# Images laid out by block of columns in DRAM, and 32 shifted rows written by ScalarE and VectorE

**Trace summary.** How to read it: one execution, slowest core, us unless ns; L and a number is a source line. 1 busy time by engine, 2 the same in 40 slices (tenths; PEclk the granted TensorE clock), 3 DMA queues, 4 the chain that set the end, 5 groups by cost and what they waited for, 6 DMA issues and landing times. The chain is left out here.

```text
span 10259.4 us, 200868 instructions
## 1 busy us (share of the span) xinstructions
PE 9390.4 (92%) x67960; PEld 8690.5 (85%) x67960; DVE 7324.6 (71%) x17379; ACT 3122.6 (30%) x3443; POOL 4792.9 (47%) x4443
## 2 busy tenths in 40 slices
PE   6999688888999899997999989977499999999989
PEld 5999555557999899997999989977499999999954
DVE  7777233336888688887888868766588888888844
ACT  2333133332235400443225500366433333323300
POOL 3555033334555455664555545555355454545500
PEclk9999599998999999998999999988799999999999
DMA  6552199995545555897765565699678787877779
GB/s 197 171 170 104 26 206 215 212 215 157 172 131 179 163 179 172 194 251 161 177 140 172 172 168 184 175 243 243 155 126 135 125 135 128 133 131 128 132 258 357
DMA packets 1488154, 1767.82 MB, mean 172 GB/s; under 512 B 839738, under 2 KB 1381760, under 8 KB 1419392
## 3 DMA queue, kind: packets, MB, share of 16 engines
q1 hardware_dynamic: 1487584, 1760.68, 70.7%
HBM read 845.92 MB, written 578.81 MB: 139 GB/s over the span
## 5 line engine op out<-in xcount | busy, mean ns | idle before, releaser
L260 PE MATMUL du_sum<-du_high,sw_down_high 96*96 96x256 f32 x6132 | 1080.3, 285 | 64.3 <-DVE du_high L307 37.9
L260 PE MATMUL du_sum<-du_low,sw_down_high 96*96 96x256 f32 x6132 | 1115.4, 290 | 0.2
L716 POOL TENSOR_TENSOR rl_wide<-rl_wide,rl_state 96x512 f32<-96x512 f32 x510 | 827.9, 1646 | 553.1 <-ACT rl_state L630 430.0
L260 PE MATMUL du_sum<-du_high,sw_down_low 96*96 96x256 f32 x6132 | 1072.9, 283 | 0.0
L1757 PE MATMUL gf_four<-gf_full_high,l_w_hid_full_high 128*128 128x256 f32 x3072 | 884.5, 288 | 66.1 <-DMA gf_left<-gf_full_high 45.2
L260 PEld LDWEIGHTS du_sum<-du_high,sw_down_high 96*96 96x96 f32 x6132 | 824.5, 163 | 72.3 <-DVE du_high L307 39.7
L932 POOL TENSOR_TENSOR gf_full_low<-gf_sums,gf_full_high 96x2080 fp32r<-96x2080 f32 x128 | 596.2, 4658 | 612.1 <-DVE gf_hid_a L1841 607.1
L318 POOL TENSOR_TENSOR du_low<-du_lines,du_high 96x128 fp32r<-96x128 f32 (+1 forms) x1024 | 617.1, 603 | 559.0 <-DVE du_lines L308 558.9
L1757 PE MATMUL gf_four<-gf_full_low,l_w_hid_full_high 128*128 128x256 f32 x3072 | 870.4, 283 | 5.4 <-DMA gf_left<-gf_full_low 5.4
L1757 PE MATMUL gf_four<-gf_full_high,l_w_hid_full_low 128*128 128x256 f32 x3072 | 873.9, 284 | 0.0
L1757 PE MATMUL gf_four<-gf_left,l_w_hid_left_twice 128*128 128x256 f32 x3072 | 871.8, 284 | 0.0
(11 more groups left out here) (228 smaller groups left out, 25101.5 us busy)
## 6 DMA issues: line engine op xcount, KB each, us to landing
co_raw<-in_x_chunks SPq DMA_DIRECT2D x64, 1728.0 KB, 7.0
up<-du_wide SPq DMA_DIRECT2D x128, 768.0 KB, 12.4
down<-du_lines SPq DMA_DIRECT2D x28, 3072.0 KB, 21.5
right<-rl_lines SPq DMA_DIRECT2D x28, 3072.0 KB, 17.4
rl_wide<-up SPq DMA_DIRECT2D x64, 1024.0 KB, 10.4
du_lines<-down SPq DMA_DIRECT2D x28, 2048.0 KB, 8.9
rl_lines<-right SPq DMA_DIRECT2D x28, 2048.0 KB, 10.3
gf_left<-gf_full_high SPq DMA_DIRECT2D x128, 389.8 KB, 5.5
```

The costliest lines, as they stand in the source:

```text
L260: mm = self.nc.tensor.matmul(self.half_line(r, c), w[0:kk, k, :], x[0:kk, (r - 1) % RING, 2 * c:2 * c + 2, k:k + PAIRS], start=(n == 0 and ...
L716: nc.gpsimd.tensor_tensor(at, at, by_sub_block(row), ALU.add).then_inc(placed, 1)
```

**Timings so far.**

| what | value |
|---|---|
| time, median of 3 | 10,240.55 us |
| profiled execution | 10,261.64 us, span 10,259.4 us |
| busy: PE, DVE, ACT, POOL | 92%, 71%, 30%, 47% of the span |
| granted TensorE clock, mean | 0.956 of full speed |
| DMA | 1,488,154 packets, 1,767.82 MB, 172 GB/s; 1,381,760 packets under 2 KB, of them 839,738 under 512 B |
| value stage | about 1,275 to 2,350 us |
| right-left back legs | about 4,141 to 4,736 us (layer 1) and 6,537 to 7,325 us (layer 2) |
| gated stage | about 7,420 to 9,700 us |

**Reference program.**

```python
x = x + _L0_conv_ref(_gn(x), ...)   # 1x1 and 3x3 depthwise convolutions, channel attention, projection
x = x + _L1_conv_ref(_gn(x), ...)   # four sweeps: down, up, right, left
x = x + _L2_conv_ref(_gn(x), ...)   # the same, with other weights
x = x + _L3_conv_ref(_gn(x), ...)   # gated 1x1 and 3x3 convolutions, 8x8 FFT filter
# x: (4, 48, 256, 256) float32. _gn: normalisation over 16 groups of channels.
# one step of a sweep, over the 256 rows (or columns) in turn:
def f(carry, inp):
    nxt = inp + _conv1d(carry, w, b)   # 48 -> 48 channels, 5 taps
    return (nxt, nxt)
```

**Patch.** x1, x2 and x3 become tensors by block of columns: for each block of 16 columns, row parity and channel there is one run of 8,192 elements (32 KB), followed by 1,024 elements of padding. A load or store by block of columns has one such run for each partition; one by rows has pieces of 1 KB (all batches) or 256 B (one batch), 36 KB apart. The image `up` stays as it was. In the value stage the two DMAs per strip that fill partitions 96 to 127 are replaced by a ScalarE copy (high part) and a VectorE copy (low part, made two strips ahead). The x1 store becomes two DMAs of 48 partitions.

```diff
-TURNED = ("up", "x2")
+TURNED = ("up",)
+BY_COLUMN = ("x1", "x2", "x3")
+PAD = 1024
+
+
+def image(nc, name):
+
+
+    if name in BY_COLUMN:
+        t = nc.dram_tensor(name, [NB, 2, C, TILE + PAD], F32).ap()
+        return t[:, :, :, 0:TILE].rearrange("w h c (k q s) -> w h c k q s", k=NB, q=2)
+    return nc.dram_tensor(name, [NB, NB, 2, 2, C, B, SUB], F32).ap()
...
+        return [(t[:, :, :, hb, wp].rearrange("w h c s -> c (w h) s"), v[wp * C:(wp + 1) * C]) for wp in range(2)]
...
+        block = t[wb].rearrange("h c k q s -> (h c) (k q s)")
+        return [(block[part], tile[part]) for part in (UPPER, LOWER)]
...
+        self.beside_high, self.beside_low = ph.sem("beside_high"), ph.sem("beside_low")
+        self.pieces = 2 if plain else 3
...
-            s = self.src[hb][:, :, :, :, bass.ds(b, 1)].rearrange("wb hp wp c b s -> (wp c) (wb hp) (b s)")
+            for wp in range(2):
+                s = self.src[:, :, :, hb, wp, SUB * b:SUB * b + SUB].rearrange("w h c s -> c (w h) s")
+                sp.dma_start(d[wp * C:(wp + 1) * C], s).then_inc(self.raw_in[k], 16)
+            return
...
-                sp.dma_start(full[C2:128, 0:n], full[0:128 - C2, 1:n + 1]).then_inc(done[u % self.slots], 16)
+                if not self.plain:
+                    sp.dma_start(full[C2:128, 0:n], full[0:128 - C2, 1:n + 1]).then_inc(done[u % self.slots], 16)
                 sp.dma_start(left[at + C - (128 - C2):at + LEFT, 1:n + 1], full[C:C2, 0:n]).then_inc(done[u % self.slots], 16)
                 sp.dma_start(left[at:at + C - (128 - C2), 0:n], full[128 - C2:C, 1:n + 1]).then_inc(done[u % self.slots], 16)
...
+        if self.plain:
+            self.ph.hold(act, self.beside_high, AHEAD + NSTRIP * b + 2 * hb - 2)
...
+            n = self.rows * PITCH - 1
+            beside = self.full["high"][u % self.slots][C2:128, :, :].rearrange("p r j -> p (r j)")
+            self.nc.scalar.copy(beside[:, 0:n], rows[0:128 - C2].rearrange("p r j -> p (r j)")[:, 1:n + 1])\
+                .then_inc(self.beside_high, 1)
+
+    def copy_low_beside(self, dve, b, u):
+
+        n = self.rows * PITCH - 1
+        low = self.full["low"][u % self.slots]
+        dve.wait_ge(self.rest, AHEAD + NSTRIP * b + u + 1)
+        self.nc.vector.tensor_copy(low[C2:128, :, :].rearrange("p r j -> p (r j)")[:, 0:n],
+                                   low[0:128 - C2, :, :].rearrange("p r j -> p (r j)")[:, 1:n + 1])\
+            .then_inc(self.beside_low, 1)
...
     def wait_high(self, pe, b, u):
-        pe.wait_ge(self.next_high[u % self.slots], 48 * (NSTRIP // self.slots) * b + 48 * (u // self.slots) + 48)
+        if self.plain:
+            pe.wait_ge(self.beside_high, AHEAD + NSTRIP * b + u + 1)
+        per = 16 * self.pieces
+        pe.wait_ge(self.next_high[u % self.slots], per * (NSTRIP // self.slots) * b + per * (u // self.slots) + per)
 
     def wait_low(self, pe, b, u):
-        pe.wait_ge(self.next_low[u % self.slots], 48 * (NSTRIP // self.slots) * b + 48 * (u // self.slots) + 48)
+        if self.plain:
+            pe.wait_ge(self.beside_low, NSTRIP * b + u + 1)
+        per = 16 * self.pieces
+        pe.wait_ge(self.next_low[u % self.slots], per * (NSTRIP // self.slots) * b + per * (u // self.slots) + per)
 
     def passes(self, u, full_high, full_low, left_twice, left_low):
...
-                d = dst[hb][:, :, :, :, b].rearrange("wb hp wp c s -> (wp c) (wb hp) s")
-                sp.dma_start(d, rs.raw[hb % RAWS][:, :].rearrange("p (k s) -> p k s", s=SUB)).then_inc(stored[hb % RAWS], 16)
+                rows = rs.raw[hb % RAWS][:, :].rearrange("p (k s) -> p k s", s=SUB)
+                for wp in range(2):
+                    d = dst[:, :, :, hb, wp, SUB * b:SUB * b + SUB].rearrange("w h c s -> c (w h) s")
+                    sp.dma_start(d, rows[wp * C:(wp + 1) * C]).then_inc(stored[hb % RAWS], 16)
...
+                        u = 2 * hb + e + BESIDE_AHEAD
+                        if u < NSTRIP:
+                            rs.copy_low_beside(dve, b, u)
+                        elif not last:
+                            rs.copy_low_beside(dve, b + 1, u - NSTRIP)
...
+            for u in range(BESIDE_AHEAD):
+                rs.copy_low_beside(dve, 0, u)
+            with dve.Fori(0, B - 1) as b:
+                batch(b, False)
+            batch(B - 1, True)
...
-    dram = {n: nc.dram_tensor(n, [NB, NB, 2, 2, C, B, SUB], F32).ap() for n in ("x1", "x2", "up", "x3")}
+    dram = {n: image(nc, n) for n in ("x1", "x2", "up", "x3")}
```

More of the change, by code:

```diff
@@ L508, in right_left_phase @@
 def right_left_phase(nc, names, src, taps_right, taps_left, right, dst, residual, stats, patches=None):
+    WHOLE_IN, BACK_OUT = (32 if n in BY_COLUMN else 64 for n in names)
     with Phase(nc, "rl") as ph:
@@ L588, in _ @@
                         sp.wait_ge(measured, m - 1)
-                        sp.wait_ge(back_out[(m - 2) % 3], 64 * ((m - 2) // 3 + 1))
+                        sp.wait_ge(back_out[(m - 2) % 3], BACK_OUT * ((m - 2) // 3 + 1))
                         load_residual(m + 1)
@@ L602, in _ @@
             for k in range(3):
-                sp.wait_ge(back_out[k], 64 * len(range(k, NB, 3)))
+                sp.wait_ge(back_out[k], BACK_OUT * len(range(k, NB, 3)))
             if patches is not None:
@@ L705, in place @@
             def place(m, tile, count, first=False):
-                pool.wait_ge(whole[tile], 64 * count + 64)
+                pool.wait_ge(whole[tile], WHOLE_IN * count + WHOLE_IN)
                 for r in range(BLK):
@@ L904, in pool_clear @@
         pool.sem_inc(self.conved, self.lead)
-        for s in {id(x): x for x in (self.summed, self.rounded, self.rest)}.values():
+        for s in {id(x): x for x in (self.summed, self.rounded, self.rest, self.beside_high)}.values():
             pool.sem_inc(s, AHEAD)
@@ L1568 @@
 STORED_AFTER = 6
+BESIDE_AHEAD = 2
 def value_phase(nc, src, scale, shift, w_v, dst, stats):
@@ L1594, in before_load @@
                 if n >= 0:
-                    ph.hold(sp, stored[n % RAWS], 16 * (n // RAWS) + 16)
+                    ph.hold(sp, stored[n % RAWS], 32 * (n // RAWS) + 32)
                     ph.hold(sp, measured, n + 1)
@@ L1606, in _ @@
             for k in range(RAWS):
-                sp.wait_ge(stored[k], 16 * B * NB // RAWS)
+                sp.wait_ge(stored[k], 32 * B * NB // RAWS)
         @block.scalar
@@ L1644, in _, with batch @@
         def _(dve):
-            dve.sem_inc(added, 4)
-            with dve.Fori(0, B) as b:
+            def batch(b, last):
                 for to, whole in zip(current, w_v):
@@ L1662, in _ @@
                     for part in range(4):
-                        last = nc.vector.bn_stats(
+                        last_stats = nc.vector.bn_stats(
                             stats[:, bass.ds(b, 1), hb * 4 + part, :].rearrange("p b s -> p (b s)"),
                             rs.raw[hb % RAWS][:, part * 512:(part + 1) * 512])
-                    last.then_inc(measured, 1)
+                    last_stats.then_inc(measured, 1)
+            dve.sem_inc(added, 4)
+            for u in range(BESIDE_AHEAD):
[3 more added lines that the diff above has]
+            batch(B - 1, True)
 def gated_phase(nc, p, src, scale, shift, mixed):
```

**After the run.** Change in run time: -2.6%.

The kernel with the change takes 9,967.63 us (median of 4 runs, 9,962.47 to 9,981.61), the kernel before 10,238.42 us beside it. The ratio is 0.9736, 95% interval 0.9721 to 0.9752: 271 us or 2.6% faster.

The account below looks back on a forecast made before the run. The prediction took full DMA queues to bound the value stage and nearly full ones to delay the back legs. Gains of 75, 125 and 20 us took 10,240 to about 10,020 us, range 9,920 to 10,130 us.

Parts of the forecast that it names:

- The value stage: Value stage: two of six on-chip copies per strip leave the queues, winning 75 us of roughly 100 us of TensorE waits.
- The DMA engines are full: Value stage: all sixteen DMA engines are full throughout, at a share of 1.02, while TensorE is busy 950 of 1,090 us.
- The copies on ScalarE and VectorE: Value stage: one added 32-row copy per strip on each engine, some 1.3 us, 170 us over the stage; both have room.
- The back legs: Back legs of the right-left stages: 32 KB runs instead of 1 KB shorten queues, winning 125 us in layer 2, 20 in layer 1.
- The rival, that pieces 36 KB apart in DRAM are slow: Value stage: scattered pieces cost 4 us per block, 256 us, against 145 us won; about 10,350 us; chance of slower 0.04.

**Why the prediction came out in size, and where its reasons were wrong.**

The prediction was 10,020 us (9,920 to 10,130), and the time 9,967.63 us. Its two parts were each worth about half: with the ScalarE and VectorE copies alone the kernel took 10,117.21 us, and with the new layout of the images alone 10,101.70 us, each against 10,248.83 us for the kernel before beside them. Of the 220 us that the prediction summed, one part was too small, and the other came out in size by luck, as most of it had another cause.

**The value stage: right in kind, too small.** I counted 75 us of about 100 us of waits for shifted rows, as four of the six DMAs per strip stay. The stage shortened by 113 us, from 1,068.9 to 956.2 us. With the ScalarE and VectorE copies alone and the old layout it took 956.4 us, so the copies, and the two DMAs per strip that they replace, are the whole cause. The step that failed is the assumption that the remaining DMAs would keep some of the waits: these fell from 101.5 us behind the first matmul (79.0 + 55.6 - 33.1) to 4.1 us. TensorE's busy time fell as well, from 948 to 925 us, and 11 us were given back to the later copy of the weights. "The DMA engines are full" was only half of the reason. With the same bytes put back to a tile that no compute engine reads, the stage took 1,059.3 us; with two nearly empty DMAs per strip in their place, 999.8 us at a DMA share of 0.77. So about 59 us are bytes and 44 us are the DMAs as such; 10 us stay open. The stage runs in a circle: a load of rows, ScalarE's and GpSimd's work on them, SyncE's DMAs for the low rows, and only behind these the next load. A turn took 16.70 us in the kernel before, where TensorE needs about 14.25 us.

**The copies on ScalarE and VectorE: right.** I counted 170 us for each engine. ScalarE's busy time grew by 170 us (333 to 503), VectorE's by 245 us (334 to 579), for a reason told below, and neither set the pace of the stage.

**The back legs: the size right, the cause wrong.** I put 125 us in layer 2 and 20 us in layer 1 down to runs of 32 KB in place of 1 KB. The legs gave 118 and 35 us. But with the pieces of 1 KB put back in the same two DMAs they took 707.9 and 557.4 us: put back alone, the small pieces cost 37 us in layer 2 and nothing in layer 1. With runs of 32 KB kept, and only the cut between the two DMAs moved from partition 32 to partition 48, they took 831.6 and 598.5 us, more than before the change. The largest cause that the runs show in the back legs is thus which partitions one DMA spans. Before, the residual of layer 1 (x1) and the result of layer 2 (x3) went in DMAs of partitions 0 to 47 and 48 to 95, x2 in DMAs of 0 to 31 and 32 to 95; the change gave x1 and x3, by column, the cut at 32 that x2 had. I had read the diff as a change of run length and had not compared the partitions of the DMAs.

In layer 1 nothing but the cut by partitions moved the leg: with small pieces it took 557.4 us, with four DMAs of half the run 557.8 us, and with the change 557.7 us. In layer 2 the shares are not settled. With x3 alone in the old form the leg took 765.8 us, so x3 holds 95 of its 118 us; the remaining 22 us belong to x2, where only the pieces and the number of DMAs changed. The number of DMAs counts too: four of half the run in place of two, with the cut at 32, took 714.1 us, 43.5 us more. If the 37 us of the pieces and these 43.5 us simply added up, 37 us would be left for the cut of x3; half of the 161 us that moving the cut of both images cost would be 80 us. Both are estimates; pieces of 1 KB in four DMAs with the cut at 32, and one image's cut moved alone, were not tried.

The shares of the DMA engines in the legs, 0.93 and 0.91 by my reading, were off too: the stretches I read reach 121 us beyond the end of the first leg and leave out the first 123 us of the second. Within the legs the shares were 0.99 and 0.89.

The rate shows the effect of the cut: in the leg of layer 1 the DMA engines moved 243 GB/s at a share of 0.72, and with the cut at 48, 226 GB/s at 0.89. The Trainium skill, in "SBUF — State Buffer", section "Door 1: The DMA port swizzle", says that the ports that a transfer reaches depend on bits of the partition number: 0 to 63 reach no more than the 8 ports of 0 to 31, and 64 and above the 8 others. By that rule partitions 32 to 95 reach all 16 ports and 0 to 31 eight, while 0 to 47 reach eight, unevenly, and 48 to 95 twelve; the traces agree in direction, as do the quarters 0-15, 16-31, 32-63 and 64-95, none of which reaches more than eight by it, and which took 600.1 and 842.6 us. The Trainium skill, in "DMA: Bandwidth & Descriptors", section "Why a DMA increments its semaphore by 16 and not by 1", lets a transfer run on the largest number of engines up to 16 that divides its outermost dimension, which is 16 for 16, 32, 48 or 64 partitions alike, so the number of engines is by it not the difference. No run here shows single engines or ports: that the partitions of a DMA make the difference is measured, that it is by their ports is not.

Layer 1 has no room for more gain by faster DMAs: TensorE is busy for 555.85 of 558 us there.

**The rival, that pieces 36 KB apart in DRAM are slow: did not come.** With the layout alone the value stage, its DMA engines at a share of 1.03, took 1,067.0 us against 1,068.9. The padding of 4 KB that belongs to this layout was not varied, so whether the pitch of 36 KB matters stays open.

**What I did not count.** The gated stage became 18 us shorter and the last stretch 14 us. The first is told below. The last stretch took 448.4 us both with the copies alone and with the layout alone, and 446.1 to 452.8 us in all nine other kernels, so its 14 us follow neither part; what they are stays open.

**What to carry to other kernels.**

When DMAs bind, look at which partitions each one spans as well as at its run length: 96 partitions cut into 32 to 95 and 0 to 31 did what 48 and 48 could not, for 41 and 161 us in two legs, at the same bytes and packets. And when a load is issued in program order behind other DMAs, look for the circle from load to load and count its steps: a DMA between the low rows and the load costs its issue there, even where its bytes are nothing (44 us over 64 turns here, 0.7 us a turn, with issues of 0.5 us). An edit that changes two things at once needs each varied alone: here the visible one, the run length, was the smaller.

**What the runs showed that was not expected.**

Cutting a transfer into more DMAs by partitions can undo its gain: four DMAs of 32, 32, 16 and 16 partitions took 842.6 us in the leg where two of 64 and 32 took 670.6 us and four of 64, 32, 64 and 32 partitions with half the run 714.1 us.

VectorE's copy of 32 partitions takes from 0.82 to 3.63 us, median 1.26 us, by what GpSimd does at the time. Its mean of 1.9 us over 128 copies makes 244 us. Here it starts while GpSimd's subtraction runs (to 1809.49) and ends 0.70 us after it; another, with GpSimd idle, took 0.83 us:

```profile
1806.50 2.99 POOL L971 TENSOR_TENSOR va_full_low<-va_block,va_full_high 96x1300 fp32r<-96x1300 f32 x1 [3.43 <-ACT va_full_high L921]
...
1808.31 1.88 DVE L933 CAST va_full_low<-va_full_low 32x1299 fp32r<-32x1299 f32 x1
...
1812.81 0.83 DVE L933 CAST va_full_low<-va_full_low 32x1299 fp32r<-32x1299 f32 x1
```

The Trainium skill, in "SBUF — State Buffer", section "Who interferes with whom", says that a VectorE copy in a two-port mode and GpSimd lock a shared pair of ports against each other for a whole instruction. The two durations agree with that, if the copy runs in such a mode, which no run here shows. As VectorE had room, it cost the stage nothing that shows.

The gated stage, whose code is the same on TensorE, took 2,361 and 2,364 us in the two kernels without the ScalarE and VectorE copies of the value stage (the one before and the one with the layout alone), and 2,338 to 2,343 us in the others. TensorE pauses before its first matmul at the three changes of batch (total us, times, longest), in the kernel before

```profile
PE gf_four L1757 <- issue: 20.9, 3, 7.4
```

and in the kernel with the change

```profile
PE gf_four L1816 <- issue: 5.4, 3, 2.4
```

The timeline shows one of the three pauses in each:

```profile
8042.58 0.37 PE L1757 MATMUL gf_four<-gf_full_high,l_w_hid_full_high 128*128 128x256 f32 x1 [6.63 <-issue]
```

```profile
7776.75 0.38 PE L1816 MATMUL gf_four<-gf_full_high,l_w_hid_full_high 128*128 128x256 f32 x1 [0.92 <-issue]
```

The difference of the totals, 15.5 us, is most of the 17.6 us by which the stage shortened. With the layout alone the pauses took 22.3 us, with the copies alone 3.3 us. "Issue" is time in which the engine waited for nothing that the profile shows. Why it differs between kernels with the same instructions there was not tried and stays open.
